# Attention scores on one core: the score group for the maxima ahead of the group for the exponentials

## The chip, the core and the metric

The kernel runs on one core of a Trainium2 chip. Every time is in device microseconds (us). An execution is timed as a whole; a hardware profile of one execution tells what the five engines and the DMA queues did in it. Before the change three executions took 655.21, 656.47 and 657.24 us, median 656.47. Changes of less than about 0.3% (2 us) can't be told from none.

## The reference

The program is a transformer layer on 16 batches of 256 tokens with 256 features, conditioned by a 64-wide vector per batch, and a conditioned layer norm behind it. What matters here is the attention (16 heads of 16 features):

```
xn = gamma * rmsnorm(x) + beta
q, k, v = split(xn @ W_q.T), split(xn @ W_k.T), split(xn @ W_v.T)
attn = softmax(scale * einsum('bnqd,bnkd->bnqk', q, k), axis=-1)
o = einsum('bnqk,bnkd->bnqd', attn, v)
x = x + a_alpha * (o @ W_o.T)
```

A SwiGLU layer with 1024 hidden features and the layer norm follow, batch by batch.

## The kernel before

The kernel has two phases. Phase 1 does the attention of all 16 batches in a software pipeline; phase 2 (from about 375 us on) does the feed-forward layer and the norm, and the change does not touch it.

**A step of phase 1.** Step i works on several batches at once: on the exponentials of batch i, on the maxima of batch i+1, on the projections of batch i+2, and on the output of batch i-1. A step has 8 slots, u = 0 to 7, each with two of the 16 heads (e = 0 and 1). Steps run from -3 to 16; those from 1 to 10 are a hardware loop of two steps to a turn.

**Scores are computed twice.** In one layout (tokens on the partitions) they serve only for the row maximum: `max_scores` (L919) multiplies 48 rows of stacked q by 48 rows of stacked k (each number split in two parts of lower precision) into `mx`, and VectorE's reduce (L636) takes the negated maxima. In the other layout (keys on the partitions) they serve for the exponentials: `softmax_scores` (L955) multiplies 64 rows, among which stand the negated maxima as two extra rows of the q stack against ones in the k stack, into `st`, so that the maximum is already subtracted when ScalarE takes the exponential (L497). Each group is four matmuls of 128x256. In the rows below, st(u) and mx(u) stand for the groups of slot u.

**What a group waits for.** `mx` and `st` have one buffer each. mx(u) waits for the reduce of slot u-1 (`max_done[u - 1]`), st(u) for the exponential of slot u-1 (`exp_done[u - 1]`). In slots 0 and 4 mx also waits for the DMA that gathers the stacks (`qk_in`), and st for the DMA that writes the maxima into the q stack (`m_in`). TensorE takes its work in the order in which the program issues it.

**What else stands in a slot.** Behind the two groups come, in slots 0, 2, 4 and 6, the weighted values (`pv`, L987, 16 matmuls), and then the dense work of `dense` (L816): projections (L764), transposes of the maxima (L808, slots 0 and 4), of the values (L813, slot 3), of the inputs (L793, slot 4), of the attention output (L877, slot 5, which waits for VectorE's `o_tok`), and the output projection (slot 7).

**The other engines' order in a step.** ScalarE: exponential of each slot, and between them the copies of q (slot 1), k (`kn` L534, behind exponential 3) and of the output (`ot` L543, behind exponential 5). VectorE in slots 3 to 6: maxima of slot 3, the low part of k (`kn` L649), the divisions (L655, L657), maxima of slot 4, divisions, the split of the maxima of slots 0 to 3 (`nmt` L642, L644), maxima of slot 5, low part of `ot`, maxima of slot 6. SyncE issues all the DMAs in one queue: the spread of q and k to DRAM (`qk_scratch`, L263 and L265), the gather back into the stacks (`qs`, `ks`, L273), which waits until the spread has landed, and behind the gather the four loads of the maxima (`qs<-nmt`, L288), which st(0) of the next step waits for.

Of the kernel before, what the change touches and what calls it, by code (L numbers as in the profile page):

```python
# [58 lines left out]
def build(nc, a):  # L59
# [4 lines left out]
    with ctx:  # L64
# [111 lines left out]
        def has(b):  # L176

            return not isinstance(b, int) or 0 <= b < B
# [13 lines left out]
        def wait(eng, s, n):  # L192

            if not isinstance(n, int) or n > 0:
                eng.wait_ge(s, n)

        def wait_dma(eng, pair, b, par, n):

            eng.wait_ge(pair[par], (b - par) * (8 * n) + 16 * n)
# [556 lines left out]
        def _(pe):  # L756
# [149 lines left out]

            def step(i, p):
                for u in range(SLOTS):
                    if has(i):
                        softmax_scores(u, i, p)  # L910
                    if has(i + 1):
                        max_scores(u, i + 1, 1 - p)
                    if u == 0 and has(i - 1):
                        weighted_values(NG - 1, i - 1, 1 - p)
                    if u in (2, 4, 6) and has(i):
                        weighted_values(u // 2 - 1, i, p)
                    dense(u, i, p)

            def max_scores(u, b, par):  # L919

                if u % HS == 0:
                    wait_dma(pe, qk_in[u // HS], b, par, GATHERS)

                if u >= 1:
                    wait(pe, max_done[u - 1], b + 1)
                else:
                    wait(pe, max_done[SLOTS - 1], b)
                for t in range(TT):
                    for e in range(2):
                        lo, hi = STK * e, STK * e + ROWS  # L930
                        op = te.matmul(mx[:, e, t * L:(t + 1) * L], qs[par][lo:hi, u, t * P:(t + 1) * P], ks[par][lo:hi, u, :],  # L931
                                       start=True, stop=True)
                op.then_inc(mx_ready[u], 1)
# [21 lines left out]
            def softmax_scores(u, b, par):  # L955

                if isinstance(b, int) and b == 0 and u == 0:

                    pe.wait_ge(ones_in, 16 * 4)
                    pe.wait_ge(cond_out, 6)  # L960
                if u % HS == 0:
                    wait_dma(pe, m_in[u // HS], b, par, 4)

                if u >= 1:
                    wait(pe, exp_done[u - 1], b + 1)
                else:
                    wait(pe, exp_done[SLOTS - 1], b)
                for t in range(TT):
                    for e in range(2):
                        lo, hi = STK * e, STK * (e + 1)  # L970
                        op = te.matmul(st[:, e, t * L:(t + 1) * L], ks[par][lo:hi, u, t * P:(t + 1) * P], qs[par][lo:hi, u, :],  # L971
                                       start=True, stop=True)
                op.then_inc(st_ready[u], 1)

            def weighted_values(grp, b, par):

                wait(pe, exp_done[2 * grp + 1], b + 1)
                if grp >= 1:

                    wait(pe, pv_done[grp - 1], b + 1)  # L980
                else:
                    wait(pe, v_done, b + 1)
                    wait(pe, pv_done[NG - 1], b)
                for t in range(TT):
                    for k in range(GRP):
                        h = GRP * grp + k
                        op = te.matmul(acc[32 * k:32 * (k + 1), :], v[par][:, t, h, :], prob[:, h % RING, t, :],  # L987
                                       start=t == 0, stop=t == TT - 1)
                op.then_inc(pv_ready[grp], 1)

            phase1(pe, step)

            def ffn_step(b, p):
# [66 lines left out]
```

## Time and profile before

| | us |
|---|---|
| median of three executions | 656.47 |
| the profiled execution | 656.77 |
| its span, from the first to the last instruction | 654.9 |
| TensorE busy | 598.9 (91%) |
| VectorE busy | 432.3 (66%) |
| ScalarE busy | 335.1 (51%) |
| GpSimd busy | 302.7 (46%) |
| mean granted TensorE clock | 0.966 |

Busy time is a share of the whole span; the two phases differ, so what limits a step of phase 1 is read from rows of that phase. In a row of a timeline the first number is the start, the second the duration, and the brackets at the end tell how long the engine sat idle before it and what released it. A row with x4 merges four instructions; since matmuls overlap, the end of one group is read from the start of the next.

### The profile page before, as it was taken

To read this page: it belongs to the slowest core of one execution; us is meant where nothing else is said; L and a number is where in the kernel's file an instruction comes from. 1 tells how busy PE (TensorE), PEld (TensorE's weight loads), DVE (VectorE), ACT (ScalarE), POOL (GpSimd) and SP (SyncE) were. 2 spreads that over 40 slices of the span, in tenths; PEclk is the share of its full clock that TensorE was granted. 3 is DMA by queue.
4 is the path that set the end of the run, shared out by engine and by line. 5 is a ranking of instruction groups with operands and counts; after the bars stand their busy time and mean duration, and the time that the engine had idled before them with its cause. 6 is when DMAs were issued, how large, how long until landed. Compare 5 with 4: busy or idle time off the path is not lost.

```text
span 654.9 us, 14884 instructions
## 1 busy us (share of the span) xinstructions
PE 598.9 (91%) x5494; PEld 513.8 (78%) x5494; DVE 432.3 (66%) x773; ACT 335.1 (51%) x720; POOL 302.7 (46%) x373
## 2 busy tenths in 40 slices
PE   4488798999999999999988899999999999999994
PEld 3366576777767667777655699999999999999993
DVE  5266477676777766777674347667677676676664
ACT  2215575566766666666557334444444444444431
POOL 8211144223443323443121156666666676666653
PEclk9768799899999999999899999999999999999997
DMA  6655475665676665775540101111010111111110
GB/s 172 186 172 174 105 219 187 209 179 151 212 219 200 209 177 149 217 217 173 162 100 12 58 1 41 42 41 35 27 36 23 40 40 40 40 40 40 42 41 33
DMA packets 40551, 73.06 MB, mean 112 GB/s; under 512 B 5544, under 2 KB 18472, under 8 KB 40520
## 3 DMA queue, kind: packets, MB, share of 16 engines
q1 hardware_dynamic: 40520, 72.64, 38.0%
q8 instruction: 20, 0.33, 0.2%
q14 instruction: 11, 0.09, 0.0%
HBM read 42.60 MB, written 29.43 MB: 110 GB/s over the span
## 4 chain that ended last, share of the span: by engine, by line
PE 67%; DMA 14%; SPq 6%; issue 4%; DVE 3%; ACT 3%; POOL 3%; DVEq 0%; POOLq 0%; ACTq 0%
PE g L764 17%; PE mx L764 14%; PE st L764 14%; DMA qk_scratch<-kn 9%; PE pv L764 7%; PE pv L987 6%; PE st L971 6%; SPq L288 4%; DMA qs<-nmt 4%; PE mx L931 3%; DVE kn L649 2%; SPq L273 1%; ACT kn L534 1%; ACT prob L497 1%; PE g L793 1%
## 5 line engine op out<-in xcount | busy, mean ns | idle before, releaser
L636 DVE TENSOR_REDUCE neg_max<-mx 128x4 f32<-128x1024 f32 x128 | 156.3, 1221 | 85.8 <-PE mx L931 85.6
L497 ACT ACTIVATE prob<-st 128x1024 f32<-128x1024 f32 x128 | 131.3, 1026 | 112.7 <-PE st L971 112.7
L431 POOL TENSOR_TENSOR qs<-prob,qs 128x256 fp32r<-128x256 f32 x128 | 101.5, 793 | 80.2 <-ACT qs L570 78.3
L764 PE MATMUL st<-xn,w_ffn 128*128 128x256 f32 x768 | 100.8, 281 | 0.0
L764 PE MATMUL mx<-xn,w_ffn 128*128 128x256 f32 x768 | 100.0, 280 | 0.0
L764 PEld LDWEIGHTS mx<-xn,w_ffn 128*128 128x128 f32 x768 | 93.8, 188 | 0.4 <-issue 0.4
L764 PEld LDWEIGHTS st<-xn,w_ffn 128*128 128x128 f32 x768 | 93.7, 188 | 0.0
L971 PE MATMUL st<-qs,ks 64*128 64x256 f32 x512 | 66.2, 337 | 20.9 <-DMA qs<-nmt 16.6
L971 PEld LDWEIGHTS st<-qs,ks 64*128 64x128 f32 x512 | 39.7, 190 | 41.8 <-issue 19.4
L987 PE MATMUL pv<-prob,v 128*32 128x256 f32 x1024 | 69.8, 390 | 0.0
L764 PE MATMUL pv<-w_ffn,qs 128*128 128x256 f32 x384 | 65.7, 279 | 4.0 <-POOL qs L431 3.9
L931 PE MATMUL mx<-ks,qs 48*128 48x256 f32 x512 | 58.6, 307 | 9.7 <-DMA ks<-qk_scratch 7.8
L575 ACT ACTIVATE prob<-st 128x256 f32<-128x256 f32 x64 | 24.6, 385 | 82.5 <-PE st L764 82.5
L764 PE MATMUL g<-w_ffn,qs 128*128 128x256 f32 x384 | 65.1, 278 | 0.0
L764 PE MATMUL g<-xn,w_attn 128*128 128x256 f32 x384 | 63.5, 314 | 1.3 <-POOL xn L381 1.3
L764 PEld LDWEIGHTS g<-xn,w_attn 128*128 128x128 f32 x384 | 54.2, 212 | 10.7 <-issue 9.1
L706 DVE SCALAR_TENSOR_TENSOR prob<-prob,mx 128x256 f32<-128x256 f32 x64 | 26.8, 418 | 53.2 <-ACT prob L575 53.2
L405 POOL CAST w_ffn<-w_stage 128x512 f32 (+1 forms) x12 | 7.3, 610 | 117.0 <-DMA w_stage<-in_ffn_w 117.0
L570 ACT ACTIVATE qs<-prob 128x256 fp32r<-128x256 f32 x128 | 52.5, 410 | 14.0 <-DVE prob L708 13.9
L764 PEld LDWEIGHTS pv<-w_ffn,qs 128*128 128x128 f32 x384 | 53.8, 189 | 4.6 <-POOL qs L431 4.6
L931 PEld LDWEIGHTS mx<-ks,qs 48*128 48x128 f32 x512 | 42.2, 198 | 14.6 <-DMA ks<-qk_scratch 8.0
L764 PEld LDWEIGHTS g<-w_ffn,qs 128*128 128x128 f32 x384 | 53.6, 188 | 0.0
(86 smaller groups left out, 873.6 us busy)
## 6 DMA issues: line engine op xcount, KB each, us to landing
qs<-qk_scratch SPq DMA_DIRECT2D x64, 192.0 KB, 3.5
ks<-qk_scratch SPq DMA_DIRECT2D x64, 192.0 KB, 3.9
qk_scratch<-qn SPq DMA_DIRECT2D x16, 512.0 KB, 4.0
qk_scratch<-kn SPq DMA_DIRECT2D x16, 512.0 KB, 3.4
crow<-cond_rows SPq DMA_DIRECT2D x16, 384.0 KB, 3.8
x_sb<-in_x SPq DMA_DIRECT2D x16, 256.0 KB, 3.8
qk_scratch<-qn SPq DMA_DIRECT2D x16, 256.0 KB, 4.6
qk_scratch<-kn SPq DMA_DIRECT2D x16, 256.0 KB, 4.2
```

Of the source, the lines that this page charges most:

```text
L288: sp.dma_start(plain(qs[par][row:row + 1, HS * half:HS * (half + 1), :]).rearrange("o s (t q) -> o (s t) q", q=P), plain(nmt[half][HS * TT ...
L431: gp.tensor_tensor(h_lo[:, j, :], h_full[:, j, :], plain(h_hi[:, j, :]), ALU.subtract).then_inc(hl_done[j], 1)
L497: sc.activation(prob[:, k:k + 2, :, :].rearrange("p k t q -> p (k t q)"), st[:].rearrange("p e n -> p (e n)"), ACT.Exp, scale=SCALE).then_ ...
L570: sc.activation(h_hi[:, j, :], h_full[:, j, :], ACT.Copy).then_inc(hh_done[j], 1)
L575: sc.activation(th[:, j % 4, :], gh[j % 4][:, 0:L], ACT.Tanh, scale=0.5).then_inc(tanh_done[j], 1)
L636: ve.reduce_max(neg_max[:, u // HS, :, u % HS, :], mx[:].rearrange("p e (t k) -> p e t k", t=TT), AX.X, negate=True).then_inc(max_done[u], 1)
L649: ve.tensor_tensor(dst[:, 1, :, :], src[:].rearrange("p (m q) -> p m q", m=KT), plain(dst[:, 0, :, :]), ALU.subtract).then_inc(done, 1)
L706: ve.scalar_tensor_tensor(ug[:, j % 4, :], th[:, j % 4, :], 1.0, gh[j % 4][:, 0:L], ALU.add, ALU.mult).then_inc(ug_done[j], 1)
L764: op = te.matmul(out, lhs(l, k), rhs(r, k), start=start and k == 0 and n == 0, stop=stop and k == tiles - 1 and n == 2)
L931: op = te.matmul(mx[:, e, t * L:(t + 1) * L], qs[par][lo:hi, u, t * P:(t + 1) * P], ks[par][lo:hi, u, :], start=True, stop=True)
L971: op = te.matmul(st[:, e, t * L:(t + 1) * L], ks[par][lo:hi, u, t * P:(t + 1) * P], qs[par][lo:hi, u, :], start=True, stop=True)
L987: op = te.matmul(acc[32 * k:32 * (k + 1), :], v[par][:, t, h, :], prob[:, h % RING, t, :], start=t == 0, stop=t == TT - 1)
```

## The change

In every slot the call of `max_scores` moves ahead of the call of `softmax_scores`. Nothing is added or removed; the waits go along with their groups.

```diff
             def step(i, p):
                 for u in range(SLOTS):
+                    if has(i + 1):
+                        max_scores(u, i + 1, 1 - p)
                     if has(i):
                         softmax_scores(u, i, p)
-                    if has(i + 1):
-                        max_scores(u, i + 1, 1 - p)
                     if u == 0 and has(i - 1):
                         weighted_values(NG - 1, i - 1, 1 - p)
```

In steps 0 to 14 both groups exist, so 15 x 8 = 120 pairs change places. The order of the other four engines' instructions stays as it is.

On TensorE, the end of a step and the head of the next stood so before; L764 with `ot` is the output projection of slot 7, behind it begins slot 0 of the next step:

```order
L971 MATMUL st<-qs,ks 128x256 x4
L931 MATMUL mx<-ks,qs 128x256 x4
L764 MATMUL g<-w_attn,ot 128x256 x12
L971 MATMUL st<-qs,ks 128x256 x4
L931 MATMUL mx<-ks,qs 128x256 x4
L987 MATMUL pv<-prob,v 32x256 x8
L808 MATMUL pv<-ident,neg_max 16x128
```

And with the change:

```order
L931 MATMUL mx<-ks,qs 128x256 x4
L971 MATMUL st<-qs,ks 128x256 x4
L764 MATMUL g<-w_attn,ot 128x256 x12
L931 MATMUL mx<-ks,qs 128x256 x4
L971 MATMUL st<-qs,ks 128x256 x4
L987 MATMUL pv<-prob,v 32x256 x8
L808 MATMUL pv<-ident,neg_max 16x128
```

Between the output projection and st(0) there now stands mx(0) of the next step, and pv follows st(0) directly.

The other place is slots 5 and 6, on TensorE, from the transposes of the attention output (L877) to the projection in slot 6. Before:

```order
L971 MATMUL st<-qs,ks 128x256 x4
L931 MATMUL mx<-ks,qs 128x256 x4
L877 MATMUL g<-ident,o_tok 128x128 x4
L764 MATMUL g<-w_attn,xn 128x256 x6
L971 MATMUL st<-qs,ks 128x256 x4
L931 MATMUL mx<-ks,qs 128x256 x4
L987 MATMUL pv<-prob,v 32x256 x8
```

And with the change:

```order
L931 MATMUL mx<-ks,qs 128x256 x4
L971 MATMUL st<-qs,ks 128x256 x4
L877 MATMUL g<-ident,o_tok 128x128 x4
L764 MATMUL g<-w_attn,xn 128x256 x6
L931 MATMUL mx<-ks,qs 128x256 x4
L971 MATMUL st<-qs,ks 128x256 x4
L987 MATMUL pv<-prob,v 32x256 x8
```

The first group behind the projection in slot 5 is now mx(6), with its wait for the reduce of slot 5; st(6) stands behind it.

## Rows read from the trace of the kernel before

**Rows 1.** Waits of TensorE: who waited for whom, us in total, times, longest.

```profile
PE st L971 <- DMA qs<-nmt: 16.6, 13, 3.6
```

**Rows 2.** Chain of work that ended last, from 100 to 260 us: start, us, what.

```profile
135.05 0.50 PE st L971 x4
...
154.82 0.50 PE st L971 x4
...
163.67 0.60 ACT kn L534
164.30 0.70 DVE kn L649
165.43 3.72 DMA qk_scratch<-kn
170.06 0.67 SPq L288
...
172.14 1.77 DMA qs<-nmt
173.95 0.50 PE st L971 x4
...
184.56 4.29 DMA qk_scratch<-kn
...
233.14 0.50 PE st L971 x4
...
253.04 0.50 PE st L971 x4
```

**Rows 3.** Timeline of TensorE in the step from 154.82 us.

```profile
162.21 0.51 PE L971 MATMUL st<-qs,ks 64*128 64x256 f32 x4
...
167.51 0.63 PE L877 MATMUL g<-ident,o_tok 128*128 128x128 f32 x4 [0.21 <-DVE o_tok L657]
...
168.78 0.51 PE L971 MATMUL st<-qs,ks 64*128 64x256 f32 x4
169.12 0.43 PE L931 MATMUL mx<-ks,qs 48*128 48x256 f32 x4
```

**Rows 4.** Timeline of VectorE in the same step: maxima of slots 5 and 6.

```profile
167.79 1.20 DVE L636 TENSOR_REDUCE neg_max<-mx 128x4 f32<-128x1024 f32 x1
...
169.59 1.23 DVE L636 TENSOR_REDUCE neg_max<-mx 128x4 f32<-128x1024 f32 x1
```

**Rows 5.** Timeline of TensorE: the group st(0) at the head of six steps.

```profile
93.75 0.51 PE L971 MATMUL st<-qs,ks 64*128 64x256 f32 x4 [0.20 <-DMA qs<-nmt]
...
114.61 0.50 PE L971 MATMUL st<-qs,ks 64*128 64x256 f32 x4 [1.94 <-DMA qs<-nmt]
...
272.54 0.50 PE L971 MATMUL st<-qs,ks 64*128 64x256 f32 x4 [0.60 <-DMA qs<-nmt]
...
291.39 0.50 PE L971 MATMUL st<-qs,ks 64*128 64x256 f32 x4
...
312.21 0.50 PE L971 MATMUL st<-qs,ks 64*128 64x256 f32 x4 [1.91 <-DMA qs<-nmt]
...
333.64 0.50 PE L971 MATMUL st<-qs,ks 64*128 64x256 f32 x4 [1.04 <-DMA qs<-nmt]
```

**Rows 6.** Windows of three steps: busy time by engine, granted clock (PEclk), DMA share, GB/s.

```profile
core 0: us, PE busy (x) PEld busy (x) DVE busy (x) ACT busy (x) POOL busy (x), PEclk, DMA share, GB/s
...
114.60:135.00 20.40, 20.17 (x194) 14.88 (x194) 13.77 (x19) 13.04 (x22) 6.14 (x8) 0.92 0.64 188
...
253.00:272.50 19.50, 18.68 (x194) 13.89 (x194) 14.17 (x20) 12.95 (x22) 7.01 (x8) 1.00 0.67 196
...
312.20:333.60 21.40, 20.17 (x194) 15.18 (x194) 14.48 (x20) 13.05 (x22) 4.21 (x6) 0.92 0.60 168
```

**Rows 7.** Queue of SyncE: the gather of k, and its DMA's us to landing.

```profile
169.17 0.78 SPq L273 DMA_DIRECT2D ks<-qk_scratch  x2
...
ks<-qk_scratch SPq DMA_DIRECT2D x2, 192.0 KB, 3.3
```

## The prediction

> **What bounds the kernel now.** I read the engines' busy shares first (TensorE 91%, the next 66%), then TensorE's waits, then the chain of work that ended last, and at last the timelines of one step on TensorE and VectorE. The waits show one name far ahead in phase 1: st(0), the first group of a step, waited for the DMA of the maxima 13 times, 16.6 us in all [rows 1]. The chain shows why: a ring that closes once a step. From st(0) at 154.82 TensorE works without a stall to st(3) at 162.21 [rows 2, 3], 7.39 us later. ScalarE takes exponential 3 and then the copy of k (163.67), VectorE its low part (164.30 to 165.00), SyncE spreads it to DRAM (165.43, landed 3.72 us later), gathers it back, then issues four loads of the maxima (from 170.06), the last of which lands 1.77 us after 172.14, and st(0) of the next step starts at 173.95 [rows 2]. The period of this ring was 19.13 us here and 19.90 between 233.14 and 253.04 [rows 2]. I call it ring A.
>
> TensorE's own work is nearly as long. The step from 272.54 ended at 291.39 without any wait at its end [rows 5]: 18.85 us, the floor that TensorE sets before (path B). So phase 1 is two near-equal limits, and the sum has to follow both.
>
> **The ring under the change.** Ring A runs through st(0) to st(3) on TensorE. Before, the groups mx(0), mx(1), mx(2) lie between them; after, mx(1), mx(2), mx(3). It is the same count of the same four matmuls (one group takes 169.12 - 168.78 = 0.34 us to the start of the next [rows 3]), and the dense work between is the same. The copy of k stands behind exponential 3, so behind st(3), as before. So A neither gains nor loses by the order: the wait of st(0) that mx(0) now fills comes back as mx(3), which used to run after st(3). That mx(0) itself doesn't hold st(0) up I take from its gather: issued at 169.17 in two parts over 0.78, landed 3.3 after issue [rows 7], so by about 172.9, a full 1.0 ahead of st(0).
>
> One link of A may shorten. The transpose of the maxima of slots 4 to 7 follows st(0) and pv without mx(0) between, about 0.3 earlier; behind it SyncE issues the loads of the second half and then the spread of q. The spread of k, which stands behind all these in the queue, waits for VectorE anyway. Whether it lands earlier when q's is out of its way is open: two k spreads at the same place took 3.72 and 4.29 [rows 2], a spread wider than the 0.3 in question. I bound the gain by 0 and 0.3 us a step and take 0.1.
>
> The Trainium skill (SBUF — State Buffer, "Can I just issue two DMAs to hit both halves?") has all DMAs of a kernel on the same 16 engines, where concurrent ones serialize. By that rule the whole 0.3 would reach k's landing; the two landings above don't settle it. It would move the sum by some 0.2 us in each step that ring A sets, 1 us in all.
>
> **TensorE's floor under the change.** Here the change costs. VectorE's string from the low part of k at 164.30 on is closed (divisions, maxima 4, divisions, split, maxima 5), hangs on ring A and stays where it was. Maxima 5 runs from 167.79 to 168.99 [rows 4]. Before, slot 6 began with st(6) at 168.78 and mx(6) followed at 169.12, just behind the end of maxima 5 [rows 3]. Now mx(6) leads and can't start before about 169.05: 0.27 later, and st(6), pv and all behind them with it. Earlier in the step nothing is won that lasts, since slot 5's transposes wait for VectorE's division, which is part of the same string (167.51, idle 0.21 [rows 3]). And at the end of the step mx(0) now stands ahead of st(0): another 0.34. So the floor from st(0) to st(0) rises by 0.61 to 19.46 us.
>
> **The sum, step by step.**
> - Seven loop steps from 154.82 to 291.39 (136.57 us [rows 2, 5]). Two lie under the new floor: 19.13 rises by 0.33, 18.85 by 0.61. The other five, 173.95 to 272.54, take 98.59, at most 98.59 - 5 x 19.46 = 1.29 above it; with 0.1 a step from the DMAs they give back 0.5. Together +0.4; bounds +0.94 (DMAs unchanged) and -0.35 (all on the floor).
> - The step that ended at 93.75 had only 0.20 us of wait [rows 5]: 0.61 - 0.20 = +0.4.
> - Two steps with a lowered clock. Before st(0) at 114.61 and at 312.21 TensorE sat idle 1.94 and 1.91 us, and the granted clock of the steps that began there was 0.92, against 1.00 in the step from 253.04 [rows 5, 6]; a part of them ran at the lower of the two levels, 1.2 GHz. TensorE's busy time rose from 18.68 to 20.17 [rows 6]: 1.49 us. After an idle of 1.04 (333.64 [rows 5]) no such fall followed. With the change TensorE reaches this place 0.27 later and then has mx(0) to do, so the idle shrinks to about 1.91 - 0.61 = 1.3 us, in two pieces. I take it that the clock then stays up: nearer 1.04 than 1.91. The step 114.61 to 135.05 (20.44 [rows 2, 5]) falls to the floor, -0.98; 312.21 to 333.64 (21.43) loses 1.49. If the clock falls all the same, the first gains nothing and may lose 0.61, the second stays.
> - Three steps that end in long DMA waits (the ones before 71.76, 114.61 and 312.21): 0 to -0.3 each, taken as -0.1, together -0.3.
> - The step from 333.64, the last with both groups: mx(0) runs within the wait of 1.04, and no batch is left to pay it back to: -0.3, between 0 and -0.34.
>
> Sum: 0.4 + 0.4 - 0.98 - 1.49 - 0.3 - 0.3 = -2.3 us. The profiled execution took 656.77 (span 654.9 and 1.87 around it), so 654.5; the median of the runs lies 0.3 lower, so **654.2 us** against 656.47. Low end, every step on its bound: -0.35 - 0.98 - 1.97 - 0.9 - 0.34 = -4.5, so 651.9. High end of the sum: 0.94 + 0.41 + 0.61 = +2.0, so 658.4.
>
> **The rivals.**
> - *The clock falls all the same, and ring A carries the rest: no change.* Then the two clock terms are gone and the sum is about +0.2, 656.6 us. For it: the idle of 1.3 us lies between what was followed by a fall and what was not, and the DMA that ends the wait comes no earlier. Against: mx(0) splits the idle.
> - *The maxima become the bound: slower.* The place is slot 7. mx(7), now first, waits for maxima 6, which ended at 169.59 + 1.23 = 170.82 [rows 4]. VectorE has the low part of the output ahead of it, and that follows ScalarE's copy behind exponential 5; st(5) now stands behind mx(5), so this string moves by 0.5 to 0.7, and maxima 6 to about 171.4. mx(7)'s turn comes at about 171.6. It decides from the point where maxima 6 ends after that; a hold of 0.3 us makes the floor 19.76, 7 x 19.76 - 136.57 = +1.8 in the loop steps, +0.3 in each of three others, and no lowered clock is saved: about +2.7, **659.1 us**. Against: my own count leaves 0.2 us of room.
> - *The DMAs shorten by the full 0.3:* the sum of the low bounds, 652 to 653 us. For it: the engines' queues are busy while k is spread. Against: the two landings.
> - *The change doesn't do what it says* has no room: the order shows all 120 pairs swapped and nothing else moved.
>
> **How the numbers follow.** The forecast, with at least one of the lowered stretches gone, 0.42, its own range 652.7 to 655.6; no change 0.32; slower 0.22; the full DMA gain 0.04. What can be told from no change here is 0.3%, 2.0 us, that is below 654.5 and above 658.4. The forecast lies beyond it in most, not in all of its range (one of two stretches kept makes about -1), so faster 0.39, same 0.38, slower 0.23. The range from 651.9 to 659.3 takes in the ends of the sum and the slower rival.
>
> **What would show it.** Right: at the heads of steps mx(0) runs inside what was idle, st(0) to st(3) still takes 7.4 us, st(6) starts about 14.6 us after st(0) instead of 13.96, steps in the loop take 19.5 to 19.8, the transposes of slot 5 still wait for VectorE, and the granted clock is 1.00 in the steps that began at 114.61 and 312.21. Wrong: loop steps under 19.4 (the floor didn't rise) or over 19.9 (a hold that I missed), a clock that still falls, or mx(0) waiting for its gather while the maxima have landed. The prediction fails as a whole if phase 2 moves, since nothing there was touched.

## The result, and the profile after

The changed kernel takes 652.99 us (median of seven executions, 651.73 to 653.42); the kernel before, in seven, 655.21 (653.08 to 657.24). The ratio, of the means, is 0.9956, with a 95% interval from 0.9937 to 0.9975: 0.44% faster, about 2.9 us; the medians lie 2.2 apart. Forecast were 654.2 us against 656.47, a gain of 2.3. The profiled execution took 652.19, span 650.4 us, against a span of 654.9 before.

The waits of TensorE answer to [rows 1] (who waited for whom, us in total, times, longest):

```profile
PE mx L931 <- DVE neg_max L636: 14.9, 46, 1.4
PE mx L931 <- DMA ks<-qk_scratch: 14.5, 5, 8.4
...
PE st L971 <- DMA qs<-nmt: 1.6, 5, 0.4
```

The wait of st(0) for the maxima, 16.6 us in 13 waits before, has shrunk to 1.6. Of the 14.5 for the gather of k, 8.4 is the first mx group of all, which waits in the kernel before too (7.8). A new name leads the list: mx waits for VectorE's maxima, 46 times. So the steps of phase 1 have gone over from the DMAs to TensorE and VectorE. The timeline of TensorE in the loop step from 151.87 us answers to [rows 3] (start, duration, what, idle before it and its releaser):

```profile
151.40 0.50 PE L931 MATMUL mx<-ks,qs 48*128 48x256 f32 x4
151.87 0.50 PE L971 MATMUL st<-qs,ks 64*128 64x256 f32 x4
...
159.35 0.40 PE L971 MATMUL st<-qs,ks 64*128 64x256 f32 x4
...
160.93 0.51 PE L931 MATMUL mx<-ks,qs 48*128 48x256 f32 x4 [0.15 <-DVE neg_max L636]
...
163.84 0.50 PE L931 MATMUL mx<-ks,qs 48*128 48x256 f32 x4 [0.40 <-DVE neg_max L636]
...
164.55 0.63 PE L877 MATMUL g<-ident,o_tok 128*128 128x128 f32 x4
...
166.09 0.50 PE L931 MATMUL mx<-ks,qs 48*128 48x256 f32 x4 [0.20 <-DVE neg_max L636]
166.43 0.40 PE L971 MATMUL st<-qs,ks 64*128 64x256 f32 x4
...
168.66 0.51 PE L931 MATMUL mx<-ks,qs 48*128 48x256 f32 x4
...
170.94 0.51 PE L931 MATMUL mx<-ks,qs 48*128 48x256 f32 x4
171.28 0.40 PE L971 MATMUL st<-qs,ks 64*128 64x256 f32 x4
```

The step takes 171.28 - 151.87 = 19.41 us and has no idle at its head: this is TensorE's new floor, forecast at 19.46. st(6) starts 14.56 us after st(0) (forecast about 14.6, before 13.96 [rows 3]). The hold is where it was looked for, at mx(6), and also at mx(5) and mx(4). VectorE in the same step, answering to [rows 4]:

```profile
161.34 0.69 DVE L649 TENSOR_TENSOR kn<-g,kn 128x512 fp32r<-128x512 f32 x1 [0.56 <-ACT kn L534]
...
164.83 1.20 DVE L636 TENSOR_REDUCE neg_max<-mx 128x4 f32<-128x1024 f32 x1
...
167.04 1.22 DVE L636 TENSOR_REDUCE neg_max<-mx 128x4 f32<-128x1024 f32 x1
```

Maxima 5 end at 166.03 and mx(6) starts at 166.09. The string behind the low part of k stands where it stood in the step (9.47 us after st(0)), as argued; only VectorE now waits 0.56 for it, since maxima 3 come early.

The windows of the two steps that had a lowered clock before [rows 6] (same columns), and, ahead of them, of the second step of phase 1 with both groups, which had one too:

```profile
72.60:92.40 19.80, 18.67 (x196) 13.92 (x198) 13.88 (x20) 12.96 (x22) 5.71 (x7) 1.00 0.67 199
...
113.00:132.40 19.40, 18.59 (x194) 13.88 (x196) 13.60 (x20) 12.96 (x22) 6.52 (x8) 1.00 0.68 201
...
308.00:327.90 19.90, 18.70 (x200) 13.79 (x196) 14.85 (x22) 12.96 (x22) 5.12 (x6) 1.00 0.65 181
```

All three ran at the full 2.4 GHz. That looked like the forecast at work; the first experiment shows that it is not the reason of the gain.

### The profile page after: what moved, and what is told of

The parts are those of the page before. It is cut to its first block, busy times and chain, and to the rows that moved or that the text cites. A ratio compares the mean times of both kernels' runs of the same rounds, so it can differ in the third digit from the quotient of the medians.

```text
span 650.4 us, 14884 instructions
## 1 busy us (share of the span) xinstructions
PE 593.0 (91%) x5494; PEld 509.5 (78%) x5494; DVE 431.2 (66%) x773; ACT 335.0 (52%) x720; POOL 303.7 (47%) x373
## 4 chain that ended last, share of the span: by engine, by line
PE 70%; DMA 11%; DVE 7%; issue 4%; SPq 4%; ACT 3%; POOL 2%; DVEq 0%; POOLq 0%; ACTq 0%
PE g L764 19%; PE mx L764 14%; PE st L764 14%; PE pv L764 7%; PE pv L987 6%; DMA qk_scratch<-kn 6%; PE mx L931 5%; PE st L971 4%; DVE neg_max L636 3%; DMA qs<-nmt 2%; DMA ks<-qk_scratch 2%; SPq L288 2%; ACT kn L534 1%; DVE kn L649 1%; PE g L793 1%
## 5 line engine op out<-in xcount | busy, mean ns | idle before, releaser
L764 PE MATMUL st<-xn,w_ffn 128*128 128x256 f32 x768 | 100.9, 281 | 0.0
L764 PE MATMUL mx<-xn,w_ffn 128*128 128x256 f32 x768 | 100.7, 281 | 0.0
L764 PEld LDWEIGHTS mx<-xn,w_ffn 128*128 128x128 f32 x768 | 94.6, 190 | 0.4 <-issue 0.4
L764 PEld LDWEIGHTS st<-xn,w_ffn 128*128 128x128 f32 x768 | 93.7, 188 | 0.0
L931 PE MATMUL mx<-ks,qs 48*128 48x256 f32 x512 | 66.3, 337 | 29.6 <-DVE neg_max L636 14.9
L931 PEld LDWEIGHTS mx<-ks,qs 48*128 48x128 f32 x512 | 39.8, 190 | 51.4 <-DVE neg_max L636 18.2
L764 PE MATMUL pv<-w_ffn,qs 128*128 128x256 f32 x384 | 65.9, 280 | 4.0 <-POOL qs L431 3.9
L764 PE MATMUL g<-w_ffn,qs 128*128 128x256 f32 x384 | 65.7, 280 | 0.0
L764 PE MATMUL g<-xn,w_attn 128*128 128x256 f32 x384 | 60.9, 306 | 1.0 <-POOL xn L381 1.0
L764 PEld LDWEIGHTS g<-xn,w_attn 128*128 128x128 f32 x384 | 52.0, 205 | 10.2 <-issue 8.3
L764 PEld LDWEIGHTS pv<-w_ffn,qs 128*128 128x128 f32 x384 | 54.0, 190 | 4.6 <-POOL qs L431 4.6
L971 PE MATMUL st<-qs,ks 64*128 64x256 f32 x512 | 53.9, 287 | 4.0 <-ACT prob L497 2.4
L764 PEld LDWEIGHTS g<-w_ffn,qs 128*128 128x128 f32 x384 | 54.1, 189 | 0.0
L575 ACT ACTIVATE prob<-mx 128x256 f32<-128x256 f32 x64 | 24.3, 381 | 56.7 <-PE mx L764 56.7
```

The lines of the kernel that those rows point to most:

```text
L575: sc.activation(th[:, j % 4, :], gh[j % 4][:, 0:L], ACT.Tanh, scale=0.5).then_inc(tanh_done[j], 1)
L764: op = te.matmul(out, lhs(l, k), rhs(r, k), start=start and k == 0 and n == 0, stop=stop and k == tiles - 1 and n == 2)
```

## The experiments

Before and after are compared below by the starts of st(0) in the timelines. "Gather" is the issue of the DMA that brings k back into the stacks, which waits until k's spread has landed; "last load of maxima" is the issue of the last of the four that st(0) waits for; "idle" is what TensorE spends idle between the output projection and st(0). Times are us after st(0), means over the nine steps from the fourth st(0) to the thirteenth, worked out from the rows of TensorE and of SyncE's queue of each profile:

| kernel | step | q issued | k issued | gather | last load of maxima | idle |
|---|---|---|---|---|---|---|
| before (one of the nine steps at a lowered clock) | 19.64 | 7.53 | 10.36 | 14.82 | 17.74 | 0.57 |
| before (second execution) | 19.68 | 7.49 | 10.20 | 14.77 | 17.69 | 0.77 |
| changed | 19.52 | 7.21 | 10.16 | 14.54 | 17.46 | 0.06 |
| changed (second execution) | 19.49 | 7.21 | 10.16 | 14.52 | 17.43 | 0.05 |
| mx first in slot 0 only | 19.28 | 7.24 | 9.94 | 14.38 | 17.30 | 0.20 |
| mx first in slots 1 to 7 | 19.68 | 7.49 | 10.43 | 14.78 | 17.70 | 0.30 |
| mx first in slots 0 to 4 | 19.59 | 7.24 | 10.19 | 14.56 | 17.48 | 0.23 |
| filler before st(0) | 19.73 | 7.49 | 10.20 | 14.67 | 17.59 | 0.13 |
| changed, q held back | 19.78 | 7.77 | 10.19 | 14.93 | 17.85 | 0.20 |
| changed, copy of k ahead | 19.20 | 7.24 | 9.54 | 14.33 | 17.25 | 0.25 |

The runs fell into three series, each with executions of the kernel before beside them (medians 655.73, 655.86 and 655.54 us), and a ratio below is to those of its own series.

The theory on trial first was the forecast's: TensorE's floor rises by 0.6, and what pays for it is mostly the clock that no longer falls. The rivals: the order itself, or a ring A that became shorter.

**The kernel before, profiled again** (no edit).

> The kernel before, profiled once more, unchanged. Theory (the gain came mostly from stretches at the lowered clock that went away): the falls of the granted clock behind the long idles before st(0), in the steps that began at 71.76, 114.61 and 312.21, are there again, or where one is missing the time is 1 to 2 us shorter. Rival (the falls were an accident of that one execution): the clock is 1.00 in these steps and the time is 655 us or more all the same.

It took 657.17 us. TensorE at the heads of the two steps that the forecast had counted on, and their windows, with the step before them in time:

```profile
114.63 0.50 PE L971 MATMUL st<-qs,ks 64*128 64x256 f32 x4 [1.54 <-DMA qs<-nmt]
...
311.94 0.51 PE L971 MATMUL st<-qs,ks 64*128 64x256 f32 x4 [1.23 <-DMA qs<-nmt]
```

```profile
114.60:134.10 19.50, 18.70 (x194) 13.89 (x194) 14.19 (x20) 12.95 (x22) 6.57 (x8) 1.00 0.68 199
311.90:332.00 20.10, 18.72 (x196) 13.91 (x196) 14.43 (x20) 12.94 (x22) 5.06 (x7) 1.00 0.66 180
71.70:94.00 22.30, 20.25 (x194) 14.66 (x194) 13.81 (x20) 13.31 (x23) 5.97 (x8) 0.92 0.60 175
```

No fall in either, behind idles of 1.54 and 1.23 us, and the time is no shorter. The rival holds: those two falls came in one of two executions, and only the third, in the step from 73.43, is there again.

The mean granted clock, which is on record for every execution, says the same of the whole time. It was 0.9684 on average over 71 executions of the kernel before and 0.9703 over the seven of the changed kernel. Among the 71, 0.001 more went with 0.31 us less, so that by this estimate the clock accounts for some 0.6 us of the 2.9.

**Filler: more work ahead of the wait, order as before.**

```diff
+                    by_tokens(g_k, lambda l, k: ot[:, l, k, :], 3, 1)
                     by_tokens(g_k, lambda l, k: ot[:, l, k, :], 3, 1).then_inc(y_ready, 1)
```

> The kernel before, with the last product of the output projection in slot 7 computed twice (6 more matmuls, about 0.7 us, into the same place), so that TensorE works longer ahead of the wait of st(0); the order of the groups as before. Theory (clock): the idles of 1.9 us shrink to 1.2, the clock stays up in the steps from 114.61 and 312.21, 1.0 and 1.5 us are won there, and the floor of 18.85 + 0.71 = 19.56 costs about 1.5 us in the loop steps that lay under it; in all 1 to 4 us under the kernel before although it does more work. Rival (the gain was the order, not the clock): 1 to 3 us above the kernel before.

659.13 us, ratio 1.0041 (1.0020 to 1.0061): slower. The windows of the two steps show the clock up:

```profile
115.80:135.40 19.60, 19.35 (x201) 14.61 (x201) 13.83 (x20) 12.95 (x22) 7.01 (x8) 1.00 0.69 200
312.90:333.40 20.50, 19.46 (x203) 14.62 (x202) 15.01 (x21) 12.95 (x22) 5.13 (x6) 1.00 0.58 163
```

The idle is filled nearly as much as by the change (0.13 a step left, against 0.06), with about the same floor, no clock falls there, and nothing is won. Filling the wait and keeping the clock up are not the gain.

**mx first in slot 0 alone.**

```diff
+                    first = u == 0
+                    if first and has(i + 1):
+                        max_scores(u, i + 1, 1 - p)
                     if has(i):
                         softmax_scores(u, i, p)
-                    if has(i + 1):
+                    if not first and has(i + 1):
                         max_scores(u, i + 1, 1 - p)
```

> mx ahead of st in slot 0 only; slots 1 to 7 as before. Theory: only mx(1) and mx(2) now lie between st(0) and st(3), one group less, so ring A (st(0), copy of k, spread, gather, loads of the maxima, next st(0)) shortens by 0.34 us a step and TensorE's floor stays at 18.85; st(0) to st(3) 7.05 instead of 7.39; loop steps 18.9 to 19.5, no fall of the clock in them; 5 to 8 us under the kernel before, 2 to 4 under the changed kernel. Rival (the gain came from the order in all slots, the maxima being served first): most of it is lost, within 1.5 us of the kernel before.

652.43 us, ratio 0.9954 (0.9927 to 0.9981): the changed kernel's whole gain, by one slot of eight. The loop steps are the forecast's (19.28 on average, without a fall of the clock in them, k issued 0.26 earlier as one group less lies between st(0) and st(3)), but the total is 3 us under the kernel before and not 5 to 8. The mean granted clock was nearly that of the kernel before beside it (0.970 and 0.969), so this gain is not the clock's. The rival, the order in all slots, falls.

**mx first in slots 1 to 7.** (`first = u != 0`.)

> mx ahead of st in slots 1 to 7; slot 0 as before. Theory: mx(0), mx(1), mx(2) and mx(3) lie between st(0) and st(3), so ring A is 0.34 us longer a step (st(0) to st(3) 7.73), nothing fills the wait before st(0), and the clock falls in the steps with long waits as before; loop steps 19.5 to 20.2; 3 to 5 us above the kernel before. Rival (order in all slots): it keeps most of the gain, 1.5 to 3 us under the kernel before.

658.19 us, ratio 1.0043 (1.0018 to 1.0067): slower, as the theory had it, a little less than its 3 to 5. The table holds what it didn't have: k goes out 0.23 us later than before (10.43), and yet the gather goes out at the same 14.78. k's landing did not follow k's issue. q's issue, 7.49, is as before. With that the theory's reason for the loss fails: the loop steps of this profile are as long as those of the kernel before (19.68), and where the 2.5 us lie isn't shown.

**mx first in slots 0 to 4**, st first in 5 to 7 (`first = u < 5`).

> mx ahead of st in slots 0 to 4, st ahead in slots 5 to 7 as before the change. Theory (the wait of mx(6) for maxima 5 is 0.27 of the rise of TensorE's floor): st(6) starts 14.0 us after st(0) instead of 14.5 and the floor is 19.2 instead of 19.43, while ring A is that of the changed kernel; the steps without idle before st(0) take 19.2, the others as they are; 0.5 to 1.5 us under the changed kernel. Rival (the floor comes from elsewhere in the step): steps without idle still take 19.4, no difference to the changed kernel.

652.17 us, ratio 0.9948 (0.9924 to 0.9973); that is not told apart from the changed kernel, where 0.5 to 1.5 us less was expected. A part of the gain may be clock here: the mean granted clock was 0.972, that of the kernel before beside it 0.967. The end of the step shows the hold gone (start and idle as above):

```profile
167.96 0.51 PE L974 MATMUL st<-qs,ks 64*128 64x256 f32 x4
168.30 0.44 PE L934 MATMUL mx<-ks,qs 48*128 48x256 f32 x4
...
172.86 0.50 PE L934 MATMUL mx<-ks,qs 48*128 48x256 f32 x4
173.28 0.50 PE L974 MATMUL st<-qs,ks 64*128 64x256 f32 x4
```

st(6) starts 13.95 us after st(0) at 154.01, and the step takes 19.27. But the mean of nine steps is 19.59 with 0.23 of idle before st(0): with the floor lower, ring A limits at nearly the same place. (The profiled execution, 657.05 us, was the slowest of the seven.) So taking the 0.27 of the hold away won nothing that could be told.

So what made ring A shorter in the changed kernel? In the table its gather goes out 0.23 us earlier than before, with k issued at nearly the same time and q 0.28 earlier. The new theory: the landing of k is set by what is queued ahead of it, q's spread above all, which the change lets go earlier.

The gather of q, which SyncE issues when q's spread has landed, bears this out across the table. In every row the gather of k goes out 2.0 to 2.2 us behind the gather of q on average, though k was issued anywhere from 2.3 us behind q (copy of k ahead) to 3.0 (changed kernel). So in this range k's landing is tied to q's and hardly to k's own issue, and what moves q moves the ring. The next runs take q and k apart.

**The changed kernel once more** (no edit).

> The changed kernel, profiled once more, unchanged. Theory (most of its gain is a ring A that is 0.2 us shorter, because q's spread is issued 0.3 us earlier, down to TensorE's floor of 19.4): the loop steps take 19.4 to 19.8 again, the gather of k is issued about 14.55 us after st(0), most steps have no idle before st(0). Rival (an accident of one execution): loop steps of 19.6 to 20.0 with idle before st(0), the gather at 14.75.

654.05 us in its one execution; step 19.49, gather 14.52, idle 0.05: the same picture in the loop steps.

**The changed kernel with q held back.**

```diff
-                    sp.dma_start(alpha[:, q, :], crow_dram[i - 1, ALPHA1].partition_broadcast(P)).then_inc(alpha_in[q], 16)
+                    for half in range(2):
+                        part = slice(half * (D // 2), (half + 1) * (D // 2))
+                        sp.dma_start(alpha[:, q, part], crow_dram[i - 1, ALPHA1, part].partition_broadcast(P)).then_inc(alpha_in[q], 16)
```

(VectorE's wait for alpha counts two loads in place of one.)

> The changed kernel, with the load of alpha, which SyncE issues ahead of q's spread, split into two halves: the same bytes, one more issue of about 0.35 us, so that q's spread goes out as late after st(0) as before the change. Theory (the gain comes from q's earlier spread): q is issued 7.5 to 7.8 us after st(0) instead of 7.2 to 7.45, the gather of k at 14.75 instead of 14.55, loop steps 19.5 to 19.9 with idle before st(0) again; 1.5 to 3 us above the changed kernel, within 1 us of the kernel before. Rival (q's place doesn't matter): within 1 us of the changed kernel.

656.72 us, ratio to the kernel before 1.0027 (1.0005 to 1.0050): the gain is gone, and a little more, 1.8 us where at most 1 was expected. SyncE's queue in the step from st(0) at 215.91, and the head of the next:

```profile
223.71 0.38 SPq L263 DMA_DIRECT2D qk_scratch<-qn  x1
...
226.09 0.37 SPq L263 DMA_DIRECT2D qk_scratch<-kn  x1
...
228.99 0.78 SPq L273 DMA_DIRECT2D qs<-qk_scratch  x2
231.01 0.77 SPq L273 DMA_DIRECT2D ks<-qk_scratch  x2
```

```profile
235.81 0.50 PE L973 MATMUL st<-qs,ks 64*128 64x256 f32 x4 [0.30 <-DMA qs<-nmt]
```

The same in the changed kernel, the step from st(0) at 210.44:

```profile
217.72 0.38 SPq L263 DMA_DIRECT2D qk_scratch<-qn  x1
...
220.62 0.37 SPq L263 DMA_DIRECT2D qk_scratch<-kn  x1
...
223.16 0.79 SPq L273 DMA_DIRECT2D qs<-qk_scratch  x2
225.21 0.77 SPq L273 DMA_DIRECT2D ks<-qk_scratch  x2
```

k goes out 10.18 us after st(0) in both. q goes out at 7.80 in the one and 7.28 in the other, and the gather at 15.10 and 14.77, in both just over 2 us behind the gather of q. Over nine steps the split held q back by 0.56 and the gather by 0.39. The order of the score groups is that of the changed kernel; what was undone is the place in the queue of q and of the loads of x and of the weights, which stand between alpha and q and went out 0.55 to 0.6 later as well. That place moved by more than the 0.28 that the change had won, which fits a loss that is also more. The run doesn't take q apart from those two loads.

**The kernel before, with the load of x, or of alpha, behind k's spread.** The block that issues the load moves behind `spread(1, kn, ...)`, in the steps from 1 on (alpha: 1 to 13).

> The kernel before, order of the scores as before; in the steps from 1 on SyncE issues the load of x (256 KB) behind the spread of k instead of ahead of the spread of q. Theory (the landing of k is set by how much is queued ahead of it, so that the 0.3 us by which the change lets q go earlier counts): q is issued about 6.9 us after st(0) instead of 7.6, k lands 0.4 to 0.6 us earlier with its issue unchanged at 10.2, loop steps fall from about 19.6 to 19.0 to 19.2; 3 to 6 us under the kernel before. Rival (a landing follows its own issue): k lands 4.5 us after issue as before, within 1 us of the kernel before.

> The kernel before, order of the scores as before; in the steps from 1 to 13 SyncE issues the load of alpha (128 KB) behind the spread of k instead of ahead of the spread of q. Theory: q is issued 0.6 us earlier (6.9 after st(0)), the gather of k goes out at 14.2 to 14.4 instead of 14.75 with k's issue unchanged at 10.2; how much of it reaches st(0) depends on whether the alpha load, now ahead of the gathers and of the loads of the maxima, holds those up: loop steps 19.1 to 19.4 and 3 to 6 us under the kernel before if not, no gain if it does as the load of x did. Rival (a landing follows its own issue): gather at 14.75, no change.

657.35 us, ratio 1.0027 (1.0004 to 1.0050), and 660.30, ratio 1.0065 (1.0038 to 1.0092): both slower. The chain of the second, in the step from 217.57 us, shows why:

```profile
228.17 3.19 DMA qk_scratch<-kn
...
234.26 3.46 DMA qs<-nmt
...
237.84 0.50 PE st L977 x4
```

Half of the theory holds plainly: k's DMA takes 3.19 here, where it took 3.72 and 4.29 [rows 2]; over the nine steps 3.19 to 3.23, against 3.55 to 4.60 in the second execution of before. The gather went out 14.02 (alpha) and 14.19 (x) us after st(0) on average, 0.6 to 0.75 earlier, with k's issue unchanged in all but the steps with a lowered clock. But the moved load is now ahead of the gathers and of the loads of the maxima, and the last of those takes 3.46 instead of 1.77 [rows 2]. This step is the longest; over the nine it takes 2.42 to 3.46, against 1.77 to 2.18 in the second execution of before. The wait only moved on in the ring. The forecast of 3 to 6 us failed for x; for alpha the other branch of the expectation came true, worse than it said.

**The changed kernel with the copy of k ahead of exponential 3**, and the same **with the load of x behind k's spread** as well. On ScalarE the block of the copy of k (slot 3) moves ahead of `exponentials(u, i)`.

> The changed kernel, and on ScalarE the copy of k stands ahead of exponential 3 instead of behind it. Theory (VectorE's string hangs on the copy of k, and on the string hang TensorE's floor and ring A): maxima 3 is early in the changed order, so the low part of k starts about 8.7 us after st(0) instead of 9.4, the waits of mx(5), mx(6) and of the transposes in slot 5 go, the floor falls to 18.5 to 18.7, and ring A shortens by as much as the DMAs let it: by 0.7 if a transfer's landing only follows its issue (5 to 9 us under the changed kernel), by about 0.2 to 0.3 if the DMA queues are full with q's spread at that time (2 to 4 us under). Rival (the string isn't what holds): within 1 us of the changed kernel.

> The changed kernel with both: the copy of k ahead of exponential 3, and the load of x behind the spread of k. Theory: the floor of 18.5 to 18.7 and a ring below 19 us; loop steps 18.6 to 19.0, 6 to 11 us under the changed kernel. Rival (landing follows issue alone): as the changed kernel with the copy of k ahead, within 1 us.

651.27 us, ratio to the kernel before 0.9931 (0.9905 to 0.9956), and 646.20, ratio 0.9851 (0.9820 to 0.9881). With the copy ahead k goes out 0.62 us earlier, the gather only 0.21: the rest is lost in the queue, as the second branch of the expectation had it. The total came out 1.7 us under the changed kernel's 652.99 of another series, a little short of its 2 to 4; the two ratios' intervals overlap, so the total alone doesn't tell these kernels apart. With x out of the way too, the queue of the step from 208.74 us looks so:

```profile
215.27 0.38 SPq L263 DMA_DIRECT2D qk_scratch<-qn  x1
...
218.22 0.37 SPq L263 DMA_DIRECT2D qk_scratch<-kn  x1
...
222.42 0.77 SPq L273 DMA_DIRECT2D ks<-qk_scratch  x2
```

```profile
208.74 0.44 PE L978 MATMUL st<-qs,ks 64*128 64x256 f32 x4
...
227.10 0.50 PE L938 MATMUL mx<-ks,qs 48*128 48x256 f32 x4
227.44 0.40 PE L978 MATMUL st<-qs,ks 64*128 64x256 f32 x4
```

The gather goes out 13.68 us after st(0), and the step takes 18.70, on TensorE's floor without idle before st(0): mx(5) and mx(6) of this step wait 0 and 0.16 us, where they waited 0.40 and 0.20. Here the moved load of x does pay: the gather leaves so early that the maxima land in time. This version beats both kernels, by 9.7 us against the kernel before in the same series (655.86).

## Why the prediction was right in its time, and where it was wrong

The accounts of two executions each, by the starts of st(0) (us):

| stretch | before | before again | changed | changed again | forecast of the change |
|---|---|---|---|---|---|
| up to the first st(0) | 50.91 | 53.22 | 51.81 | 53.25 | none |
| first three steps | 63.70 | 61.41 | 61.19 | 62.27 | +0.4 - 0.2 |
| step from 114.61 | 20.44 | 19.53 | 19.42 | 19.42 | -0.98 |
| step from 135.05 | 19.77 | 20.11 | 19.45 | 19.31 | left out |
| seven steps from 154.82 | 136.57 | 137.52 | 136.80 | 136.74 | +0.4 |
| step from 291.39 | 20.82 | 20.15 | 19.33 | 19.54 | -0.1 |
| step from 312.21 | 21.43 | 20.05 | 19.86 | 19.71 | -1.49 |
| step from 333.64 | 16.59 | 16.58 | 16.41 | 16.41 | -0.3 |
| from the last st(0) to the end | 304.67 | 306.83 | 306.13 | 305.55 | none |

The time lay in the range and near the forecast, but by luck: the two clock terms make up -2.47 of the sum of -2.3, and they failed, while a term taken at -0.5 in the loop steps held the real gain.

- *The floor* was right in place and nearly in size: 19.31 to 19.46 us in the loop steps without idle, forecast 19.46 (some lie just under the 19.4 that was named as a sign of being wrong), with the hold at mx(6) and st(6) 14.56 us after st(0). A detail was wrong: the transposes of slot 5 no longer wait; mx(5), now first, waits 0.40 in their place.
- *The order leaves ring A alone*: right for st(0) to st(3) (7.38 to 7.49 us, before 7.39) and for k's issue.
- *The clock terms* (-0.98 and -1.49) are the step that failed. Between the first profiles they came true almost to the digit, -1.02 and -1.57. But the kernel before, executed again, had no such falls and these steps took 19.53 and 20.05; against that execution the change is worth 0.11 and 0.19 there. I read what one execution showed as the kernel's property. The two executions of before had a lowered clock in three of the steps from the second on in one, and in one of them in the other. The Trainium skill (TensorE: Matmul & The Clock Gate, Part 1: The HAM clock gate) calls the warm-up at the start of a kernel run-variable. The falls seen here, in the middle of phase 1, varied as well.
- *The DMAs' gain* was mis-sized and holds the real reason. I took 0.1 of a possible 0.3 us a step; the gather goes out 0.23 earlier, and the run with q held back takes the whole gain away. One can't read a mean shift of 0.2 from two landings that differ by 0.6. The Trainium skill's rule that I had weighed (SBUF — State Buffer, "Can I just issue two DMAs to hit both halves?") has all DMAs on the same 16 engines, where concurrent ones serialize. It was nearer than those two landings: 0.23 of the 0.28 by which q went out earlier reached the gather.
- *The step before 312.21* (-0.1) was mis-sized with it: -1.49 between the first profiles, -0.6 to -0.8 between the second execution of before and the two of the changed kernel. *The step from 135.05* was left out of the sum; it gave -0.32 there.
- *The step that ended at 93.75* (+0.4) went the other way in the first profiles, 21.99 to 19.75, since a lowered clock in it was gone; the second execution of the changed kernel has one there again (20.94). It's no property of the change.
- *mx(0) doesn't hold up st(0)*: right in the loop. In the first steps it did wait for its gather, 3.26, 1.82 and 0.77 us, which is part of the 14.5 in the waits above.
- *The slower rival* (a hold at mx(7)) did not occur: 168.66 in the step shown has no idle before it, nor has mx(7) in any other step.

What is left when accidents are set aside: from the fourth to the last st(0) the second execution of before took 233.94 us, the two of the changed kernel 231.27 and 231.13. That is 2.7 to 2.8 us, beside a measured 2.9. The first execution of before took 235.62; less the 0.91 and 1.38 by which its two steps with a fall were longer than those of the second, that leaves some 2.1. Most of it is the shorter ring, down to the new floor, in 11 steps; 0.17 is the last step, where mx(0) runs within the wait. That the ring is shorter because q, and with it what is issued just ahead of it, goes out earlier is shown by holding these back; phase 2 didn't move beyond the scatter of the last row. How much each of the first three steps gives can't be told, since they scatter by more than 1 us from one execution to the next.

## What to carry to other kernels

A change of order within one engine moves the times at which other queues are fed, and the gain may sit there: here a DMA queue got its bulk 0.3 us earlier. When two limits lie within a few per cent of each other, work out both periods, by the ring of releases and by the engine's own string of holds. A cut in one that doesn't bind (the hold, the filled wait) gave nothing here; a cut in the ring alone (mx first in slot 0) gave the whole gain. And profile the kernel before twice before a sum is built on stretches that occur in a few steps only.

## What the runs showed of the hardware

k's spread landed by what stood ahead of it in the queues more than by its own issue. In all rows of the table the gather of k followed the gather of q, and so q's landing, by 2.0 to 2.2 us on average, with k issued 2.3 to 3.0 us behind q. Issued 0.23 us later behind an unchanged q, the gather behind it went out at the same 14.78; issued 0.62 earlier, it gained 0.21; with x or alpha out of its way, its own issue unchanged, it gained 0.6 to 0.75. The load moved behind it was not free: behind the 128 KB of alpha the last load of the maxima took 2.42 to 3.46 us instead of 1.77 to 2.18.

The granted clock fell behind idles of 1.91 and 1.94 us in one execution and did not fall behind 1.54 and 1.23 in another. The length of the idle alone doesn't decide it: in the profile with the load of x moved, the step from 111.60 stayed at 1.00 behind an idle of 1.77, and the step from 151.44 fell to 0.92 behind 1.68. A stretch at 1.2 GHz raised a step's TensorE time by about 1.5 us (20.17 and 20.25 us, against 18.68 and 18.70 in steps without).
